# Placing the two halves of a side job in one step of an attention pipeline

**Profiler page.** One profiled execution on the slowest core, in us unless ns is written; L12 is line 12 of the kernel. 1 busy time (PEld: TensorE's weight loads), 2 busy tenths in 40 slices (PEclk: granted clock), 3 DMA queues, 4 the chain that ended last, 5 costly groups with the idle time before them and its releaser, 6 DMA issues.

```text
span 2641.8 us, 48715 instructions
## 1 busy us (share of the span) xinstructions
PE 2457.2 (93%) x14220; PEld 1156.9 (44%) x14220; DVE 1828.2 (69%) x2065; ACT 1677.0 (63%) x3216; POOL 646.7 (24%) x743
## 2 busy tenths in 40 slices
PE   4999999999999999999999999799999999999994
PEld 2333333333333333333333333266555565566652
DVE  5887887888888888888888877145555555555551
ACT  1677777777777777777777766545544555445541
POOL 4222312312312313313313310022322222222210
PEclk8899999999999999999999998899999999999995
DMA  2132232232232232232232230104333433434333
GB/s 52 29 67 56 51 73 54 52 72 54 52 73 54 50 75 53 48 77 54 47 77 54 47 69 24 29 28 109 80 94 96 111 95 80 107 100 109 82 88 96
DMA packets 170802, 179.62 MB, mean 68 GB/s; under 512 B 36616, under 2 KB 137992, under 8 KB 170760
## 3 DMA queue, kind: packets, MB, share of 16 engines
q1 hardware_dynamic: 170760, 179.09, 29.6%
HBM read 67.81 MB, written 50.89 MB: 45 GB/s over the span
## 4 chain that ended last, share of the span: by engine, by line
PE 81%; ACT 8%; DVE 3%; issue 3%; SPq 2%; DMA 2%; POOL 1%; ACTq 0%; DVEq 0%; POOLq 0%
PE banks L1347 22%; PE banks L1359 18%; PE banks L1491 9%; PE banks L1478 6%; ACT probs L891 6%; PE banks L1502 4%; PE banks L1274 3%; PE banks L1446 2%; PE banks L1433 2%; PE banks L1237 2%; PE banks L1336 2%; DVE neg_max L1080 2%; PE banks L1284 1%; PE banks L1298 1%; PE banks L1441 1%
## 5 line engine op out<-in xcount | busy, mean ns | idle before, releaser
L1080 DVE TENSOR_REDUCE neg_max<-banks 128x1 f32<-128x1024 f32 x1024 | 1233.9, 1222 | 298.5 <-PE banks L1336 297.1
L891 ACT ACTIVATE probs<-banks 128x512 f32<-128x512 f32 x2048 | 1094.5, 601 | 360.2 <-PE banks L1347 357.1
L1347 PE MATMUL banks<-qs,ks 50*128 50x512 f32 x2048 | 802.6, 458 | 74.6 <-ACT probs L891 66.1
L1336 PE MATMUL banks<-ks,qs 48*128 48x512 f32 x2048 | 799.6, 464 | 13.3 <-DMA ks<-parts 9.5
L1347 PEld LDWEIGHTS banks<-qs,ks 50*128 50x128 f32 x2048 | 331.7, 186 | 712.1 <-ACT probs L891 407.4
L1359 PE MATMUL banks<-probs,v_ones 128*32 128x512 f32 x4096 | 552.2, 612 | 0.0
L1336 PEld LDWEIGHTS banks<-ks,qs 48*128 48x128 f32 x2048 | 333.6, 188 | 40.9 <-DVE neg_max L1080 26.8
L1491 PE MATMUL banks<-probs,v_new 128*128 128x512 f32 x512 | 262.8, 611 | 0.0
L1478 PE MATMUL banks<-ks,qs 128*128 128x512 f32 x768 | 249.2, 436 | 0.5 <-ACT rest L962 0.4
L1163 DVE TENSOR_REDUCE neg_max<-banks 128x1 f32<-128x1024 f32 x128 | 156.7, 1224 | 129.8 <-PE banks L1478 129.7
L650 POOL TENSOR_SCALAR v_ones<-v_new 128x256 f32<-128x256 f32 x64 | 25.2, 405 | 590.9 <-PE banks L1359 539.0
(11 more groups left out here) (179 smaller groups left out, 2640.0 us busy)
## 6 DMA issues: line engine op xcount, KB each, us to landing
qs<-parts SPq DMA_DIRECT2D x384, 64.0 KB, 2.3
ks<-parts SPq DMA_DIRECT2D x384, 64.0 KB, 2.3
up_dram<-centered SPq DMA_DIRECT2D x64, 256.0 KB, 3.3
z_h<-up_dram SPq DMA_DIRECT2D x64, 256.0 KB, 4.5
down_dram<-parts SPq DMA_DIRECT2D x128, 128.0 KB, 2.1
v_ones<-down_dram SPq DMA_DIRECT2D x32, 512.0 KB, 4.8
x_in<-in_x SPq DMA_DIRECT2D x16, 512.0 KB, 3.3
heads_out<-pv SPq DMA_DIRECT2D x256, 32.0 KB
```

Source lines behind the costliest of these rows:

```text
L891: nc.scalar.activation(probs[:, g % RING, q, :], banks[:, ring_bank(i, j), :], ACT.Exp, scale=SCALE0).then_inc(s_exp, 1)
L1080: nc.vector.tensor_reduce(neg_max[:, p % 2, j, c:c + 1], banks[:, 2 * j:2 * j + 2, :].rearrange("n a m -> n (a m)"), AX_X, ALU.max, negate ...
L1336: ins = nc.tensor.matmul(banks[:, 2 * (t % 2) + k, :], qs[r:r + KROWS, p, c * P:(c + 1) * P], ks[r:r + KROWS, p, k * HALF:(k + 1) * HALF], ...
L1347: nc.tensor.matmul(bank, ks[r:r + KROWS + 2, p, c * P:(c + 1) * P], qs[r:r + KROWS + 2, p, k * HALF:(k + 1) * HALF], start=True, stop=True ...
```

**Old kernel.**

| quantity | value |
|---|---|
| time, median of 3 runs (lowest to highest) | 2638.47 us (2635.75 to 2642.16) |
| profiled execution: its time, its span | 2643.53 us, 2641.8 us |
| busy: PE, PEld, DVE, ACT, POOL | 2457.2, 1156.9, 1828.2, 1677.0, 646.7 us |
| 650 to 750 us: PE, DVE, ACT, POOL busy | 95.74, 81.72, 76.64, 26.74 us of 100 |
| granted TensorE clock in that stretch | 1.00 |
| L1080 maximum, mean | 1222 ns, 1024 of them |
| L891 exponential, mean | 601 ns, 2048 of them |
| L1347 logits: idle of PE before them | 74.6 us, 66.1 of it ended by L891 |
| chain that ended last | PE 81%, ACT 8%, DVE 3% |

**Task.**

```python
x_flat = x.reshape(B, Cc, N).transpose(0, 2, 1)
x_norm = _layernorm(x_flat, ln_g, ln_b)
qkv = x_norm @ qkv_w.T                       # 8 heads of 16 channels
attn = softmax(einsum('bhnd,bhmd->bhnm', q, k) * scale)
out = einsum('bhnm,bhmd->bhnd', attn, v) ...
out = out @ proj_w.T + proj_b + x_flat
...
# second layer: 16 groups, whitening
xc = x1 - mean
cov = xc @ xc.transpose(0, 2, 1) / M + EPS * eye(G)
```

**Patch.** Eight jobs change their step; the number of jobs, their work, the engines that move them and the size of the ring stay.

```diff
 JOBS_A = sorted(
-    [(2, "tin0", "next"), (4, "tin1", "next"), (18, "tout0", "next"), (20, "tout1", "next"), (22, "tout2", "next"),
-     (24, "q0", "next"), (26, "q1", "next"), (28, "k0", "next"), (30, "k1", "next"), (32, "v0", "next"), (34, "v1", "next"),
-     (36, "proj0", "last"), (38, "proj1", "last"), (40, "mean", "last"), (46, "turn0", "last"), (48, "turn1", "last"),
+    [(4, "tin0", "next"), (4, "tin1", "next"), (18, "tout0", "next"), (20, "tout1", "next"), (20, "tout2", "next"),
+     (24, "q0", "next"), (24, "q1", "next"), (28, "k0", "next"), (28, "k1", "next"), (32, "v0", "next"), (32, "v1", "next"),
+     (36, "proj0", "last"), (36, "proj1", "last"), (40, "mean", "last"), (46, "turn0", "last"), (46, "turn1", "last"),
      (52, "gram", "last"), (56, "fold", "last")]
```

**Estimate beforehand.** TensorE was taken to bound the stretch where most jobs stand. Per element 0.7 + 0.3 - 0.3 - 0.3 = 0.4 us saved, times 16 about 7 us, gives 2632 us, range 2612 to 2654 us.

**Effect.** The edit hardly moved the run time (+0.31%).

The changed kernel takes 2647.11 us (median of 14 runs, 2644.28 to 2652.14) against 2637.68 us of the kernel before (14 runs, 2635.31 to 2642.64): a ratio of 1.0031, with a 95% interval of 1.0022 to 1.0039. It is slower by 9.4 us. The diff moves seven jobs, and not eight: tin0, tout2, q1, k1, v1, proj1 and turn1, one for each joined pair.

What follows compares the result with a forecast made beforehand.

Steps and rivals of the forecast that it cites:

- A double job delays the next exponentials, but the following two steps hold no job and give the time back.: q, k, v and projection: work of two job pairs stays on TensorE, about 6.75 us per four steps, whichever step holds it.
- The seam, 0.1 us saved per joined pair.: Change between jobs: 1.06 us before logits, 0.96 us before another small job; 0.1 us saved in each of seven pairs.
- 0.3 us back from taking q1 away from the shift.: Pair with q1 and shift takes 3.90 us, 0.5 us over its neighbour; q1 leaving it gives 0.3 us back.
- 0.3 us lost at the projection, because VectorE moves both halves ahead of the next maximum.: Projection: two VectorE moves, 742 ns each; second logit half waits for the first move, 0.3 us of new wait.
- 0.1 us lost at each of tin, tout and turn, because the ring leaves the next logits less room.: Short turns: exponentials and job moves must both come before the next logits; 0.1 us lost each, 0.3 us.
- The way to the other side, 2656 us, if every joined pair stalls TensorE for 0.3 us.: Double job takes two of three banks; seven stalls cost 2.1 us against 1.0 us saved; chance of slower 0.25.

**Why the prediction was wrong.**

The prediction was 2632 us, faster by 6 us (0.4 us saved per element, of which 16 make 6.4 us); measured were 2647.11 us against 2637.68 us. The time lies in the stated range of 2612 to 2654 us, but the kernel went the other way. The main cause: TensorE got back only part of its work from the pairs of steps (an even one and the odd one behind it) that lost their job. With three banks in the ring, TensorE issues three logit halves there and then stands until the first exponential has freed a bank, with the values queued behind the fourth half. Two jobs in separate pairs fill both holes; two jobs in one pair fill one. Per job, joining cost 0.86 us and emptying gave back 0.70 us; four joined pairs of q, k, v and projection make 0.66 us per turn, 13 full turns 9 us. An additional score matmul in those emptied pairs cost 0.07 us per turn, the same matmul in the same steps of the kernel before 0.67 us: that shows the hole, and that a job had filled it. Why the hole is there (fourth half waiting for the first exponential) is read from the trace, where that wait ends at an exponential, and confirmed by moving the values ahead of the fourth half: an emptied pair then took 2.24 us instead of 2.69 us. Half of the hoped-for gain per turn was lost again in the pairs behind, and the whole kernel took 2653.14 us, no less than before that edit, so the hole is shown and a remedy is not.

- **"A double job delays the next exponentials, but the following two steps hold no job and give the time back."** This is the step that failed. The first half holds and does no harm. The second does not: an empty pair takes 2.61 to 2.78 us, and not the 3.38 - 1.06 = 2.32 us of its work. That sentence needs a ScalarE that is still working off its backlog; it had caught up during the values and stood idle for 0.59 us, so that the chain of exponentials began anew with the next logits. The kernel before already showed empty pairs at 2.69 us (700.12 to 702.81, 1.26 us of it up to the fourth half) in its timeline:

```profile
700.12 0.49 PE L1347 MATMUL banks<-qs,ks 50*128 50x512 f32 x1
...
701.38 0.50 PE L1347 MATMUL banks<-qs,ks 50*128 50x512 f32 x1 [0.24 <-ACT probs L891]
...
702.81 0.49 PE L1347 MATMUL banks<-qs,ks 50*128 50x512 f32 x1
```

- **The seam, 0.1 us saved per joined pair.** The direction was right, the size half of it: two long jobs take 1.91 us joined and 2 x 1.05 us apart. With the second jobs put one step later the full pairs grew by 0.19 us each, and the kernel took 2658.07 us. For the short jobs (tin, tout, turn) the pairs grow by 0.49 to 0.55 us with the added job.
- **0.3 us back from taking q1 away from the shift.** Missed. A shift (a transpose issued in step 26) costs about half a microsecond over its pair in either place: 3.90 against 3.37 us with q1, 3.17 against 2.69 us alone. The pair of q1 and shift gave back 0.73 us, 0.03 us more than the mean.
- **0.3 us lost at the projection, because VectorE moves both halves ahead of the next maximum.** Missed. VectorE did move both halves ahead of the next maximum, but the first of them while TensorE still computed the second, and TensorE met no wait: its double pair takes 4.23 us, like that of q. VectorE's timeline in the changed kernel:

```profile
737.25 1.23 DVE L1080 TENSOR_REDUCE neg_max<-banks 128x1 f32<-128x1024 f32 x1 [0.43 <-PE banks L1336]
738.39 0.74 DVE L1030 SCALAR_TENSOR_TENSOR x<-banks,pb,x_res 128x512 f32<-128x512 f32 x1
...
739.14 0.75 DVE L1030 SCALAR_TENSOR_TENSOR x<-banks,pb,x_res 128x512 f32<-128x512 f32 x1
...
739.83 1.23 DVE L1080 TENSOR_REDUCE neg_max<-banks 128x1 f32<-128x1024 f32 x1
```

- **0.1 us lost at each of tin, tout and turn, because the ring leaves the next logits less room.** Measured 0.00, 0.07 and 0.00 us per turn; joined alone they left the kernel where it was (ratio 0.9995). Their lone pairs waited for exponentials too, so little was given up by emptying one: with turn0 alone in the pair the fourth logit half starts 0.49 us behind the third (750.32 to 750.81), where 0.33 us pass in the pair of k0 with nothing to wait for (721.35 to 721.68).
- **The way to the other side, 2656 us, if every joined pair stalls TensorE for 0.3 us.** It named the right kind of wait, TensorE behind exponentials because banks are short, and the right direction. But it placed it behind the double job and in all seven joined pairs; it is in the emptied pair, 0.3 to 0.5 us over the 2.32 us of work, and counts in the four of the long jobs.

Why the ring is no longer than three: of the kernel's eight banks 0 to 3 hold the scores, 4 to 6 the ring, 7 the values, and a logit half of 512 float32 columns fills one. This agrees with the Trainium skill, "PSUM — Partial Sum Buffer", section "The four PSUM rules", which has one matmul output in at most one bank, 512 float32 columns. That a larger ring would close the hole was not tried.

**What to carry to other kernels.**

Before moving work on a saturated engine from one slot to another, price both ends by neighbours in the trace: what a slot with the work takes, and what a slot without it really takes. In a short ring of buffers a side job is not only a load, it is also the spacing that lets the consumer free a buffer; spread jobs over the slots that would otherwise wait, and join them only where the saved seam exceeds that. An added instruction whose cost is known is a cheap probe of such a hole: where it costs nothing the engine is not the limit, whatever its busy share says (95.74 of 100 us from 650 to 750 us before, 93.99 after).

**What the runs showed of the hardware that was not expected.**

- The seam around a lone f32 job of 512 columns: the second of two joined jobs adds 0.86 us, a lone one takes 1.05 us, so about 0.2 us go with the change from the logits (50 rows, float32r operands) to the job and back; which property of them makes it was not tested. The Trainium skill, "FP8 and Floating Point Precision", section "TensorE Precision Notes", counts four passes through the array for true float32; by an estimate from that, with one column a cycle assumed, 4 x 512 columns at 2.4 GHz are 0.853 us, which agrees with the joined job's 0.86 us at a granted clock of 1.00.
- Logits and scores on different rows of the array run side by side (they start at 722.45 and 722.46 us in the changed kernel), and when nothing holds them a pair starts 0.23 us behind the last (727.03 to 727.26) where the distance before was 0.34 us (726.69 to 727.03). Why they differ was not tested.
- The total of one execution varies by more than the effect looked for: ten runs of the kernel with the values ahead of the fourth half lie between 2641.51 and 2656.85 us, while the turns of its one profiled execution agree within 0.07 us. The six runs above 2652 us have a mean granted clock of 0.968 to 0.971, the four below 2648 us one of 0.973 to 0.975. In the slowest of them, the profiled one, the clock is 0.69 over 30 us where the first phase ends, and 1.00 in the profiled execution of the changed kernel. Where the other runs lose the time, and what decides the clock, was not tested.
